# Staging the experts' gate and up weights by DMA, four places deep, in a cross-attention and mixture-of-experts kernel

## The chip, the core and the metric

The kernel runs on one core of one Trainium2 chip. The metric is the device time of one execution in microseconds (us), the median of three runs. The core has these engines: PE (TensorE, matrix products, with its weight loads shown apart as PEld), ACT (ScalarE), DVE (VectorE), POOL (GpSimd) and SP (SyncE, which here only issues DMAs). Each engine takes its instructions in order, and they are tied to each other by semaphores that the program waits on by hand. Sixteen DMA engines carry out the transfers that SP, ACT and POOL issue.

## The reference

16 sequences of 512 rows of 256 numbers pass through one layer of two parts:

```
x = x + attention(layernorm(x), ctx)     # 1601 context rows, only the 32 largest scores of a row kept
x = x + ffn(layernorm(x))                # shared feed-forward + 16 experts, the best 2 for each row

# the expert e, for the rows that chose it:  silu(x @ Wg[e]) * (x @ Wu[e]) @ Wd[e], times its gate
# Wg, Wu: 16 x 256 x 128,  Wd: 16 x 128 x 256, all float32
```

## The kernel before

The kernel has three parts in time, which share their buffers.

The first, up to about 1110 us, is attention, sequence by sequence and row tile by row tile (64 tiles of 128 rows). During it the second layernorm and the routing of each sequence are made too, and POOL scatters every row (`xn2`, two buffers of four tiles) by an indirect DMA to two places in the DRAM tensor `expert_in`, one for each chosen expert. At the end a plan is made: the experts' rows are cut into `MT` = 144 tiles of 128 rows; `tile_row` has the first row of each tile, and `tile_expert` its expert.

The second part, the expert loop, is what the change touches. SP loads the rows of tile i (128 x 256 float32, 128 KB) into one of `RING` = 8 places of `xin` (`load_rows`, L493 to L495): it reads `tile_row[i]` from SBUF into a register (`value_load`), works out the address, and issues one DMA. The first eight are written out (L497); the rest are in a loop of 17 bodies of eight (L507 to L511), each after a wait until PE has turned the tile that had the place before (`s_eturn`, L510). PE's `estep(i)` (L1570) does, in this order: gate and up products of tile i - 2 (four products of 128 x 128 with 128 x 128, L1583, shown as eight matmul records), the two transposes of tile i (L1595), and the down product of tile i - 3 (L1602). ACT copies the turned rows out of PSUM (`xinT`, L1010), makes the tanh (L1006), copies the result to SBUF (L1023) and issues its store (L1015). DVE makes silu times up in two steps (L1268, L1271).

The gate and up weights of all experts lie in SBUF: `Wgu0_sb` in `work`, `Wgu1_sb` in `mem` (one for each half of the 256 input columns). PE does not read them where they lie. The matrix of the tile's expert is first copied to `staged`, a small buffer at a fixed address with two places (in `xn`). In the kernel before POOL does this (`stage`, L740 to L748): wait until the gate and up product of tile i - 2 is done (`s_gu`), read `tile_expert[i]` into a register, and make two copies of 128 x 256 float32. PE waits for both by `s_staged` (L1578). The down weights are read by PE itself, with an address from a register (`know`, L1564).

Before the loop SP waits for the scatters (`s_scat`), for 16 DMAs that write rows of zeros behind each expert's rows (`zero_pads`, half of them issued by SP, half by ACT, L400), and for the plan (L487 to L491). POOL waits for the plan, for the late weight loads (`s_late`) and for `s_rowc`. DVE starts a last piece of the plan (L1250) once the first copy is made (`s_staged`, L1248), and then its own `estep`.

The third part is the shared feed-forward. PE runs it back to back; POOL gathers the experts' results by 128 indirect DMAs (L769), the first after the last store of the expert loop has landed (L761); DVE adds them up, and SP stores the output.

Of the kernel before, what the change touches and what calls it, by code (L numbers as in the profile page):

```python
# [18 lines left out]
TPB = 4  # L19
# [20 lines left out]
def since(v, first):  # L40

    return not isinstance(v, int) or v >= first


def live(v, lag, n):

    return not isinstance(v, int) or 0 <= v - lag < n


def xattn_moe_kernel(nc, x, ctx_1024, Wq, bq, Wk, bk, Wv, bv, Wo, bo, Wr, Wg, Wu, Wd, Sg, Su, Sd, out):  # L50
    B, T, D = x.shape
    S = ctx_1024.shape[1]
    E, _, F = Wg.shape
    FS = Sg.shape[1]
    DC = D // P
# [10 lines left out]
    MT = 2 * NT + E  # L66
    RING = 8
# [35 lines left out]
    with ExitStack() as ctx:  # L103
        def sb(name, shape, dt=F32):
            return ctx.enter_context(nc.sbuf_tensor(name, shape, dt))
# [4 lines left out]
        def sem(name):  # L110
            return ctx.enter_context(nc.semaphore(name))
# [15 lines left out]
        xn = sb("xn", [P, TPB, D])  # L127
        xn2 = sb("xn2", [P, 2, TPB, D])
# [76 lines left out]
        LATE_LOADS = 2 * 2 * DC + 2  # L205
# [3 lines left out]
        TILES_PLANNED = TILES_MADE + 2  # L209
# [8 lines left out]
        def reuse(of, n):  # L218
            at[0] += n
            assert at[0] <= of.shape[1]  # L220
            return of[:, at[0] - n:at[0]]
# [24 lines left out]
        Wgu_sb = [Wgu0_sb, Wgu1_sb]  # L246
        xinT = qT[:].rearrange("p c t -> p (c t)")[:, 0:2 * D].rearrange("p (q c n) -> p q c n", q=2, c=DC)
        etanh, ehid = (xnT[:, 0, 0:2 * P].rearrange("p (q n) -> p q n", q=2),
                       xnT[:, 0, 2 * P:4 * P].rearrange("p (q n) -> p q n", q=2))
        staged = xn[:].rearrange("p (q c) f -> p q (c f)", q=2).rearrange("p q (c f) -> p q c f", c=DC)  # L250
        flat_probT = probT[:].rearrange("p c n -> p (c n)")
        at[0] = 0
        iota_t = reuse(flat_probT, TC)
# [1 line left out]
        tile_row, tile_expert = (reuse(flat_probT, MT).bitcast(I32) for _ in range(2))  # L255
# [9 lines left out]
        s_late = sem("late_weights_loaded")  # L265
# [28 lines left out]
        s_rowc = sem("row_constant_step")  # L294
# [16 lines left out]
        s_scat = [sem(f"rows_scattered{i}") for i in range(2)]  # L311

        s_held = {k: sem(f"held_{k}") for k in ("pool", "dve", "act")}

        s_count = sem("counts_summed")
        s_plan = sem("plan_step")
# [4 lines left out]
        s_ein = [sem(f"expert_rows_loaded{i}") for i in range(RING)]  # L321
        s_eturn = sem("expert_rows_turned")
        s_eturnc = sem("expert_rows_copied")
        s_staged = sem("expert_gate_up_staged")
        s_gu = sem("gate_up_done")
        s_eact = sem("expert_tanh")
        s_eh = sem("expert_hidden_step")
# [23 lines left out]
        NP = B // 2  # L351
        LEAD = 2

        def walk(eng, step, turn=None):
            for t in range(LEAD * PAIR):
                step(t, t // TPB, t % TPB, t // TPB % 2)
            if turn:

                first, per = turn.n, 2 * BATCH_TURNS
                odd = first % 2  # L360
            with eng.Fori(LEAD, NP - 1) as p:
                if turn:
                    turn.at(p * per + (first - odd - LEAD * per), odd)
                for j in range(PAIR):
                    step(p * PAIR + j, p * 2 + j // TPB, j % TPB, j // TPB)
                assert turn is None or turn.n == per + odd
            if turn:
                turn.at((NP - 1 - LEAD) * per + first - odd, odd)
            for t in range(NT - PAIR, NT + 2 * TPB):
                step(t, t // TPB, t % TPB, t // TPB % 2)  # L370
# [33 lines left out]
        def _(sp):  # L404
# [88 lines left out]
            def load_rows(i, r):  # L493
                row = sp.value_load(tile_row[0:1, bass.ds(i, 1)], min_val=0, max_val=(E - 1) * EROWS + B * T)
                sp.dma_start(xin[:, r, :], expert_in[bass.ds(row, P), :]).then_inc(s_ein[r], 16)  # L495

            for i in range(RING):  # L497
                load_rows(i, i)

            def load_kept(b, q):  # L500
# [5 lines left out]
                load_kept(b, b)  # L506
            with sp.Fori(1, MT // RING) as p:  # L507
                for r in range(RING):

                    sp.wait_ge(s_eturn, p * RING + (r + 1 - RING))  # L510
                    load_rows(p * RING + r, r)  # L511

            def finish(b, q):
                if live(b, -2, B):
                    sp.wait_ge(s_sgu, b * 2 + 2)
                    load_kept(b + 2, q)
                if live(b, 1, B):
                    sp.wait_ge(s_final, b * (2 * TPB))
                    sp.dma_start(out_t[:, bass.ds(b * TPB - TPB, TPB), :], res[:, bass.ds(b * TPB - TPB, TPB), :]).then_inc(s_out, 16)
# [15 lines left out]
        def _(pool):  # L535
# [200 lines left out]
                if j == 3 and live(b, -1, B):  # L736
                    row_constants(b + 1, (par + 1) % 2)
            walk(pool, step)

            def stage(i, q):  # L740

                if since(i, 2):

                    pool.wait_ge(s_gu, i - 1)
                pool.sem_inc(s_held["pool"], 1)
                e = pool.value_load(tile_expert[0:1, bass.ds(i, 1)], min_val=0, max_val=E - 1)
                for k in range(DC):
                    nc.gpsimd.tensor_copy(staged[:, q, k, :], Wgu_sb[k][:, bass.ds(e, 1), :]).then_inc(s_staged, 1)  # L748

            pool.wait_ge(s_plan, TILES_PLANNED)  # L750
            pool.wait_ge(s_late, LATE_LOADS * 16)
            pool.wait_ge(s_rowc, B * 2)
            for i in range(RING):
                stage(i, i % 2)
            with pool.Fori(1, MT // RING) as p:
                for r in range(RING):
                    stage(p * RING + r, r % 2)


            for r in range(RING):  # L760
                pool.wait_ge(s_ystore[r], MT // RING * 16)  # L761
# [283 lines left out]
        def _(dve):  # L1045
# [170 lines left out]
            n, a = 1, 0  # L1216
            while n < E:
                then(nc.vector.tensor_copy(incl[1 - a][:, 0:n], incl[a][:, 0:n]))
                then(nc.vector.tensor_tensor(incl[1 - a][:, n:E], incl[a][:, n:E], incl[a][:, 0:E - n], ALU.add))
                n, a = 2 * n, 1 - a  # L1220
# [24 lines left out]
            then(nc.vector.tensor_copy(shift_step[:, 0:1], shift[:, 0:1]))  # L1245
            then(nc.vector.tensor_tensor(shift_step[:, 1:E], shift[:, 1:E], shift[:, 0:E - 1], ALU.subtract))

            dve.wait_ge(s_staged, 1)  # L1248
            flat_slot, flat_yrow = slot[:].rearrange("p t k -> p (t k)"), yrow_i.rearrange("p t k -> p (t k)")
            then(nc.vector.tensor_tensor(shifted, flat_slot[:, :, None].to_broadcast([P, 2 * NT, E]),  # L1250
                                         ebase[:, None, :].to_broadcast([P, 2 * NT, E]), ALU.is_ge))
# [84 lines left out]
        def _(pe):  # L1336
            pe.wait_ge(s_const, 11)
            def product(to, terms):
                for n, (lhsT, rhs) in enumerate(terms):
                    mm = pe.matmul(to, lhsT, rhs, start=(n == 0), stop=(n == len(terms) - 1))  # L1340
                return mm
# [222 lines left out]
            def know(i, r, lag):  # L1564

                if live(i, lag, MT) and r - lag not in expert:
                    expert[r - lag] = pe.value_load(tile_expert[0:1, bass.ds(i - lag, 1)], min_val=0, max_val=E - 1)


            def estep(i, r):  # L1570
                if r == 0:

                    expert.clear()
                    know(i, r, 3)
                if live(i, 2, MT):
                    q = r % 2
                    pe.wait_ge(s_eturnc, i - 1)
                    pe.wait_ge(s_staged, i * 2 - 2)  # L1578
                    if since(i, 4):

                        pe.wait_ge(s_eh, i * 2 - 6)

                    for w in range(2):  # L1583
                        mm = product(guP[q][:, w * P:(w + 1) * P],
                                     [(staged[:, q, k, w * F:(w + 1) * F], xinT[:, q, k, :]) for k in range(DC)])
                    mm.then_inc(s_gu, 1)

                if r < BODY - 1:
                    know(i + 1, r + 1, 3)
                if live(i, 0, MT):  # L1590
                    pe.wait_ge(s_ein[r % RING], (i - r % RING) * 2 + 16)
                    if since(i, 2):
                        pe.wait_ge(s_eturnc, i - 1)
                    for c in range(DC):
                        mm = pe.transpose(turnP[r % 2][:, c * P:(c + 1) * P], xin[:, r % RING, c * P:(c + 1) * P], ident[:])  # L1595
                    mm.then_inc(s_eturn, 1)
                if live(i, 3, MT):
                    q = (r - 3) % 2
                    pe.wait_ge(s_eh, i * 2 - 4)
                    if since(i, 5):  # L1600
                        pe.wait_ge(s_y, i - 4)
                    product(yP[q][:, 0:D], [(ehid[:, q, :], Wd_sb[:, bass.ds(expert[r - 3], 1), :])]).then_inc(s_ydone, 1)  # L1602


            for i in range(MT + 6):
                estep(i, i % BODY)
# [64 lines left out]
```

## Time and profile before

| | |
|---|---|
| median of three runs | 1533.53 us (1530.01 to 1533.58) |
| the profiled execution | 1532.53 us, its span 1530.8 us |
| busy, share of the span | DVE 80%, PEld 76%, ACT 57%, POOL 54% (PE: below) |
| DMA | 143.18 MB in the span, mean 94 GB/s |
| DMA issues of the expert loop | 144 row loads by SP, 144 stores by ACT, 128 KB each |

The profile is of one execution. A busy time counts what an engine computes; register, branch and semaphore instructions and the issuing of DMAs are not in it, and are looked up on the engine's queue (SPq, POOLq, ACTq). A row of the timeline gives the start, the duration, the engine, the line, the operation with what it writes and reads, and, in brackets, how long the engine was idle before it and what ended that. DMA share is the mean busy share of the 16 DMA engines in a stretch, PEclk the granted clock of PE, 1.00 being 2.4 GHz and 0.50 being 1.2 GHz. Buffers are shown by the tensor in which they lie: `staged` is `xn`, `xinT` is `qT`, the hidden values are `xnT`, `xin` and `Wgu1_sb` are `mem`, `Wgu0_sb` is `work`, the plan's tables are `probT`.

### The profile page before, as it was taken

How to read it: one execution, taken by the hardware profiler on the slowest of the kernel's cores; microseconds unless marked ns; L12 is line 12 of the kernel's file. 1: busy time of each engine (PE TensorE's matmuls, PEld its weight loads, DVE VectorE, ACT ScalarE, POOL GpSimd, SP SyncE). 2: the span in 40 equal slices, each digit the busy share in tenths (PEclk: the TensorE clock that was granted, in tenths of full speed). 3: DMA queues.
4: the chain of work that ended last, by engine and by line, in shares of the span. 5: the costliest groups of instructions: out<-in, count | busy, mean ns of one | idle time of the engine just before them, and what ended most of it. 6: DMA issues, size and time to landing. Idle time of an engine off the chain costs nothing.

```text
span 1530.8 us, 31253 instructions
## 1 busy us (share of the span) xinstructions
PE 1457.7 (95%) x8853; PEld 1166.5 (76%) x8853; DVE 1231.7 (80%) x1933; ACT 876.1 (57%) x1815; POOL 820.9 (54%) x1193
## 2 busy tenths in 40 slices
PE   7799999999999999999999999998669999999997
PEld 4577878787787877878777787887659999965664
DVE  2999999999999999999999999999443333347777
ACT  3566676767667676666767767664336565531110
POOL 3325355556455565555556455564754444457776
PEclk9999999999999999999999999999779999999999
DMA  6001202112031111302112030111665555536665
GB/s 189 1 1 44 71 11 89 49 51 87 14 99 42 58 57 43 99 16 85 48 52 78 23 99 29 58 42 56 193 202 178 173 169 169 169 124 206 201 199 168
DMA packets 116224, 143.18 MB, mean 94 GB/s; under 512 B 10807, under 2 KB 103790, under 8 KB 116078
## 3 DMA queue, kind: packets, MB, share of 16 engines
q1 hardware_dynamic: 81838, 87.86, 18.6%
q0 software_dynamic: 12352, 33.59, 6.9%
q10 hardware_dynamic: 21888, 19.93, 3.9%
q8 instruction: 74, 1.21, 0.4%
q14 instruction: 72, 0.59, 0.1%
HBM read 86.81 MB, written 54.53 MB: 92 GB/s over the span
## 4 chain that ended last, share of the span: by engine, by line
PE 61%; issue 20%; DVE 14%; ACT 2%; POOL 1%; DMA 1%; SPq 1%; DVEq 1%; POOLq 0%; ACTq 0%
PE scoreP L1340 26%; PE pvP L1445 12%; PE outP L1340 6%; PE turnP L1340 5%; DVE work L1177 4%; PE pvP L1340 4%; PE turnP L1390 3%; DVE work L1188 3%; DVE best L1183 2%; PE turnP L1439 2%; PE turnP L1595 2%; DVE work L1142 2%; PE turnP L1397 1%; ACT memT L792 1%; ACT work L887 1%
## 5 line engine op out<-in xcount | busy, mean ns | idle before, releaser
L1445 PE MATMUL pvP<-probT,mem 128*128 128x128 f32 (+1 forms) x3328 | 427.8, 277 | 0.2
L1445 PEld LDWEIGHTS pvP<-probT,mem 128*128 128x128 f32 (+1 forms) x3328 | 404.7, 193 | 5.4 <-issue 2.0
L1183 DVE MAX8 best<-work 128x8 f32<-128x1601 f32 x192 | 350.1, 1823 | 14.2 <-DVE work L1177 5.3
L1340 PE MATMUL scoreP<-memT,qT 128*128 128x512 f32 (+1 forms) x1024 | 356.0, 500 | 0.8 <-ACT work L887 0.8
L634 POOL TENSOR_TENSOR work<-work 128x1024 f32<-128x1024 f32 (+1 forms) x128 | 220.2, 1741 | 225.9 <-ACT work L926 224.3
L1340 PEld LDWEIGHTS scoreP<-memT,qT 128*128 128x128 f32 x1024 | 188.9, 189 | 145.4 <-issue 123.2
L1188 DVE MATCH_REPLACE8 work<-best,work 128x1601 f32<-128x1601 f32 x128 | 231.8, 1811 | 0.8 <-issue 0.8
L915 ACT ACTIVATE probT<-turnP 128x512 f32<-128x512 f32 (+1 forms) x256 | 124.7, 514 | 101.5 <-PE turnP L1439 101.5
L1340 PEld LDWEIGHTS scoreP<-qT,xn 128*128 128x128 f32 x1152 | 152.4, 194 | 9.5 <-ACT qT L1010 1.8
L1340 PE MATMUL scoreP<-qT,xn 128*128 128x128 f32 x1152 | 153.9, 277 | 0.4
L1268 DVE SCALAR_TENSOR_TENSOR xnT<-xnT,scoreP 128x128 f32<-128x128 f32 x144 | 41.5, 288 | 138.3 <-ACT xnT L1006 138.3
L769 POOL DMA_INDIRECT work<-expert_out,gidx x128 | 126.0, 985 | 47.9 <-issue 46.8
L626 POOL DMA_INDIRECT expert_in<-xn,slot_i x128 | 126.1, 985 | 47.4 <-issue 32.4
L1163 DVE MAX8 best<-work 128x8 f32<-128x1601 f32 x64 | 116.0, 1812 | 37.0 <-ACT work L887 36.6
L1439 PE MATMUL turnP<-ident,work 128*128 128x128 f32 (+1 forms) x832 | 124.8, 277 | 11.6 <-issue 7.6
L884 ACT ACTIVATE work<-scoreP,rowc 128x1024 f32<-128x1024 f32 x64 | 71.3, 1114 | 99.2 <-PE scoreP L1340 92.9
L748 POOL COPY xn<-work 128x256 f32 x144 | 59.8, 415 | 121.0 <-issue 82.9
L1439 PEld LDWEIGHTS turnP<-ident,work 128*128 128x128 f32 (+1 forms) x832 | 100.7, 143 | 22.1 <-issue 8.1
L1142 DVE MATCH_REPLACE8 work<-best,work 128x1601 f32<-128x1601 f32 x64 | 115.9, 1811 | 0.0
L1177 DVE MATCH_REPLACE8 work<-best,work 128x1601 f32<-128x1601 f32 x64 | 115.9, 1811 | 0.0
L1340 PE MATMUL scoreP<-memT,Sgu_sb 128*128 128x512 f32 x256 | 112.5, 592 | 0.0
L926 ACT ACTIVATE work<-work,negmax 128x1601 f32<-128x1601 f32 x64 | 103.6, 1619 | 10.8 <-DVE work L1142 10.8
(175 smaller groups left out, 2165.7 us busy)
## 6 DMA issues: line engine op xcount, KB each, us to landing
mem<-in_ctx_dram SPq DMA_DIRECT2D x16, 1536.0 KB
mem<-expert_in SPq DMA_DIRECT2D x144, 128.0 KB, 2.1
expert_out<-work ACTq DMA_DIRECT2D x144, 128.0 KB, 1.8
res<-in_x_dram SPq DMA_DIRECT2D x16, 512.0 KB, 4.3
kept<-xn2T SPq DMA_DIRECT2D x16, 512.0 KB, 3.0
memT<-kept SPq DMA_DIRECT2D x16, 512.0 KB, 3.7
out_dram<-res SPq DMA_DIRECT2D x15, 512.0 KB, 3.3
expert_in<-xn,slot_i POOLq DMA_INDIRECT x128, 2.4
```

The source lines that it names most:

```text
L626: nc.gpsimd.indirect_dma_start(out=expert_in[:, :], out_offset=bass.IndirectOffsetOnAxis(ap=slot_i[:, q, n, k:k + 1], axis=0), in_=xn2[:, ...
L634: nc.gpsimd.tensor_tensor(prob[:, a:z], prob[:, a:z], rest[:, j % 2, a:z], ALU.subtract).then_inc(s_masked, 1)
L769: nc.gpsimd.indirect_dma_start(out=gath[:, h * TPB + r, k, :], out_offset=None, in_=expert_out[:, :], in_offset=bass.IndirectOffsetOnAxis( ...
L915: nc.scalar.activation(probT[0:r, g[0]:g[-1] + 1, :], src[0:r, 0:len(g) * P].rearrange("p (c n) -> p c n", n=P), ACT.Copy).then_inc(s_turn ...
L1142: nc.vector.match_replace(rest[:, q, :], best[:, q, 8 * ROUNDS - 8:8 * ROUNDS], rest[:, q, :], GONE).then_inc(s_last, 1)
L1163: nc.vector.max(best[:, q, 0:8], score[:, q, :]).then_inc(s_topk, 1)
L1177: nc.vector.match_replace(rest[:, q, :], best[:, q, 0:8], score[:, q, :], GONE).then_inc(s_topk, 1)
L1183: nc.vector.max(b8, rest[:, q, :]).then_inc(s_topk, 1)
L1188: nc.vector.match_replace(rest[:, q, :], b8, rest[:, q, :], GONE).then_inc(s_topk, 1)
L1340: mm = pe.matmul(to, lhsT, rhs, start=(n == 0), stop=(n == len(terms) - 1))
L1439: mm = pe.transpose(to[0:rows(c), n * P:(n + 1) * P], prob[:, c * P:c * P + rows(c)], ident[:])
L1445: mm = pe.matmul(pvP[:, h * P:(h + 1) * P], mem[0:rows(c), mq, c, h * P:(h + 1) * P], probT[0:rows(c), c, :], start=(c == 0), stop=(c == S ...
```

## The change

`staged` gets four places in `xn2` in place of two in `xn`. POOL's `stage` and its loop are gone. SP has a `stage` of its own: a wait until the gate and up product of tile i - 4 is done, a `value_load` of `tile_expert[i]`, and two DMAs from SBUF to SBUF of 128 KB each. It is put among SP's row loads: `row 0, stage 0, row 1, stage 1, ..., stage 3, row 4, row 5, row 6, row 7`, then, in the loop, the stage of tile i - 4 ahead of the wait and the load of row tile i, and four stages behind the loop. There is a semaphore for each place, counted by 16 for each DMA, and PE's wait and its operand follow that. As `xn2` is the source of the scatters, DVE's wait (L1248) is now for the scatters themselves.

```
-        staged = xn[:]...                       # two places
+        STAGES = 2 * TPB // DC                  # four
+        staged = xn2[:].rearrange("p a (q c) f -> p (a q) c f", c=DC)

 SP:
+            def stage(i, q):
+                if since(i, STAGES):
+                    sp.wait_ge(s_gu, i - (STAGES - 1))
+                e = sp.value_load(tile_expert[0:1, bass.ds(i, 1)], min_val=0, max_val=E - 1)
+                for k in range(DC):
+                    sp.dma_start(staged[:, q, k, :], Wgu_sb[k][:, bass.ds(e, 1), :].rearrange("p a f -> p (a f)")).then_inc(s_staged[q], 16)
+
+            load_rows(0, 0)
+            sp.wait_ge(s_late, LATE_LOADS * 16)
+            for i in range(STAGES):
+                stage(i, i)
+                load_rows(i + 1, i + 1)
-            for i in range(RING):
+            for i in range(STAGES + 1, RING):
                 load_rows(i, i)
...
             with sp.Fori(1, MT // RING) as p:
                 for r in range(RING):
+                    stage(p * RING + (r - STAGES), r % STAGES)
                     sp.wait_ge(s_eturn, p * RING + (r + 1 - RING))
                     load_rows(p * RING + r, r)
+            for i in range(MT - STAGES, MT):
+                stage(i, i % STAGES)

 POOL:
-            def stage(i, q): ...                # wait s_gu, value_load, two tensor_copy
-            pool.wait_ge(s_plan, TILES_PLANNED)
-            pool.wait_ge(s_late, LATE_LOADS * 16)
-            pool.wait_ge(s_rowc, B * 2)
-            for i in range(RING):
-                stage(i, i % 2)
-            with pool.Fori(1, MT // RING) as p:
-                for r in range(RING):
-                    stage(p * RING + r, r % 2)

 DVE:
-            dve.wait_ge(s_staged, 1)
+            for q in range(2):
+                dve.wait_ge(s_scat[q], NP * TPB * 2 * 16 + 16)

 PE:
-                    pe.wait_ge(s_staged, i * 2 - 2)
+                    w = (r - 2) % STAGES
+                    pe.wait_ge(s_staged[w], (i - 2 - w) // STAGES * 32 + 32)
...
-                                     [(staged[:, q, k, w * F:(w + 1) * F], xinT[:, q, k, :]) for k in range(DC)])
+                                     [(staged[:, (r - 2) % STAGES, k, w * F:(w + 1) * F], xinT[:, q, k, :]) for k in range(DC)])
```

## Rows read from the trace of the kernel before

**Rows 1.** The page: PE in 40 slices, the granted clock, the chain by engine.

```profile
PE   7799999999999999999999999998669999999997
PEclk9999999999999999999999999999779999999999
PE 61%; issue 20%; DVE 14%; ACT 2%; POOL 1%; DMA 1%; SPq 1%; DVEq 1%; POOLq 0%; ACTq 0%
```

**Rows 2.** Busy time by stretch, expert loop: PE, PEld, DVE, ACT, POOL, PEclk, DMA share, GB/s.

```profile
1225.00:1245.00 20.00, 19.92 (x154) 18.84 (x153) 7.13 (x25) 11.77 (x38) 9.66 (x26) 1.00 0.54 170
```

**Rows 3.** Timeline of one tile in the expert loop.

```profile
1243.67 1.05 PE L1340 MATMUL scoreP<-qT,xn 128*128 128x128 f32 x8
...
1244.06 0.40 POOL L748 COPY xn<-work 128x256 f32 x1 [0.80 <-issue]
...
1244.57 0.38 PE L1595 MATMUL turnP<-ident,mem 128*128 128x128 f32 x2
...
1244.78 0.60 PE L1340 MATMUL outP<-memT,xnT 128*128 x2
...
1245.22 0.50 PE L1340 MATMUL scoreP<-qT,xn 128*128 128x128 f32 x3
```

**Rows 4.** Timeline of SP's queue, from the first row load to the loop.

```profile
1123.13 0.36 SPq L495 DMA_DIRECT2D mem<-expert_in  x1
1124.26 0.36 SPq L495 DMA_DIRECT2D mem<-expert_in  x1
...
1130.87 0.34 SPq L495 DMA_DIRECT2D mem<-expert_in  x1
...
1133.16 0.35 SPq L495 DMA_DIRECT2D mem<-expert_in  x1
```

**Rows 5.** Timeline of SP's queue, in the loop.

```profile
1152.45 0.35 SPq L495 DMA_DIRECT2D mem<-expert_in  x1
1153.72 0.34 SPq L495 DMA_DIRECT2D mem<-expert_in  x1
1154.89 0.34 SPq L495 DMA_DIRECT2D mem<-expert_in  x1
1156.57 0.34 SPq L495 DMA_DIRECT2D mem<-expert_in  x1
1157.85 0.34 SPq L495 DMA_DIRECT2D mem<-expert_in  x1
```

**Rows 6.** Timeline of SP's queue, DMAs issued one behind the other (zero rows).

```profile
1111.85 0.85 SPq L400 DMA_DIRECT2D expert_in<-mem  x2
...
1112.89 0.34 SPq L400 DMA_DIRECT2D expert_in<-mem  x1
...
1118.69 0.68 SPq L400 DMA_DIRECT2D expert_in<-mem  x1
```

**Rows 7.** SP's instructions of L494 and L495: durations ns min/median/max.

```profile
L494 SPq TENSOR_LOAD <-probT x144: 263/270/599, 1122.4 to 1337.3; - x144
L495 SPq DMA_DIRECT2D mem<-expert_in x144: 337/338/1069, 1123.1 to 1338.0; - x144
```

**Rows 8.** Waits of SP's queue: total us, times, longest.

```profile
SPq L494 <- PE turnP L1595: 23.8, 82, 0.5
```

**Rows 9.** DMA issues between 1110 and 1320 us: KB each, median us to landing.

```profile
mem<-expert_in SPq DMA_DIRECT2D x132, 128.0 KB, 2.1
```

**Rows 10.** Busy time by stretch, columns as in Rows 2.

```profile
44.00:48.00 4.00, 2.90 (x11) 1.64 (x9) 3.85 (x3) 0.41 (x2) 0.00 (x0) 1.00 0.00 0
48.00:52.00 4.00, 0.00 (x0) 0.00 (x0) 4.00 (x6) 1.60 (x2) 0.00 (x0) 0.99 0.00 0
52.00:56.00 4.00, 1.45 (x7) 1.48 (x8) 3.71 (x4) 3.94 (x8) 3.90 (x3) 0.50 0.00 0
1104.00:1108.00 4.00, 1.26 (x6) 1.15 (x6) 0.58 (x3) 0.22 (x1) 3.16 (x7) 0.50 1.05 363
```

**Rows 11.** Timeline, start of the expert loop.

```profile
1121.77 2.37 DVE L1252 TENSOR_TENSOR work<-work 128x2048 f32<-128x2048 f32 x1
...
1126.83 1.92 PE L1340 MATMUL scoreP<-qT,xn 128*128 128x128 f32 x8
...
1129.16 0.29 DVE L1268 SCALAR_TENSOR_TENSOR xnT<-xnT,scoreP 128x128 f32<-128x128 f32 x1 [5.02 <-ACT xnT L1006]
```

**Rows 12.** Timeline, end of the expert loop: last gate and up product, first gather.

```profile
1351.49 1.06 PE L1340 MATMUL scoreP<-qT,xn 128*128 128x128 f32 x8
...
1358.03 1.01 POOL L769 DMA_INDIRECT work<-expert_out,gidx  x1 [7.14 <-issue]
```

More of the change, by code:

```diff
@@ L249, in xattn_moe_kernel @@
                        xnT[:, 0, 2 * P:4 * P].rearrange("p (q n) -> p q n", q=2))
-        staged = xn[:].rearrange("p (q c) f -> p q (c f)", q=2).rearrange("p q (c f) -> p q c f", c=DC)
+        STAGES = 2 * TPB // DC
+        staged = xn2[:].rearrange("p a (q c) f -> p (a q) c f", c=DC)
         flat_probT = probT[:].rearrange("p c n -> p (c n)")
@@ L323, in xattn_moe_kernel @@
         s_eturnc = sem("expert_rows_copied")
-        s_staged = sem("expert_gate_up_staged")
+        s_staged = [sem(f"expert_gate_up_staged{i}") for i in range(2 * TPB // DC)]
         s_gu = sem("gate_up_done")
@@ L738, in _ @@
             walk(pool, step)
[L740 to L748, printed above, removed]
-            pool.wait_ge(s_plan, TILES_PLANNED)
-            pool.wait_ge(s_late, LATE_LOADS * 16)
-            pool.wait_ge(s_rowc, B * 2)
-            for i in range(RING):
-                stage(i, i % 2)
-            with pool.Fori(1, MT // RING) as p:
-                for r in range(RING):
-                    stage(p * RING + r, r % 2)
             for r in range(RING):
```

## The prediction

> **What bounds the kernel now.** I read the page's slices first. PE is at nine tenths in nearly every slice, and the chain that ended last goes over PE for 61% [rows 1]. The reader should see that the dip to 8, 6, 6 is the passage from attention to the expert loop, and that behind it PE is full again. So I read the expert loop alone, in stretches of 20 us: PE is busy 19.92 of 20 us at the full clock, POOL 9.66, and the DMA engines have a share of 0.54 at 170 GB/s [rows 2]. PE is the bound there and POOL is not. The timeline of one tile says the same from near by: gate and up products start at 1243.67 and again at 1245.22, one tile in 1.55 us, and PE goes from them to the transposes and the down product without a gap; POOL's copies of 0.40 us start after an idle time [rows 3]. The work that the change takes away is thus hidden already, and what counts is where it is put. That is SP's queue, which the page does not count as busy at all. So the third view is the queue's own timeline: how long SP takes from one row load to the next when it waits for nothing.
>
> **What a row load costs SP.** Before the loop the eight loads wait for nothing: the first is issued at 1123.13, the second at 1124.26, the eighth at 1130.87, so 7.74 / 7 = 1.10 us each [rows 4]. Of this 0.27 is the read of the table into a register and 0.34 the DMA's issue [rows 7]; the rest is address work and gaps. In the loop, wait values and indices are worked out from the loop's counter as well. The shortest distances, which come back there body after body, are 1.27 for most loads, 1.17 for one, 1.68 where the loop turns (1154.89 to 1156.57), then 1.28 [rows 5]. I take them as free of waiting: a body of eight costs 6 x 1.27 + 1.17 + 1.68 = 10.5 us, 1.31 a tile. Against a tile time of 1.55 SP is thus taken for 85% already; its waits for PE come to only 23.8 us in all [rows 8].
>
> **What the change adds to SP.** `stage` is the same sequence (computed wait, table read, address, DMA) and a second DMA behind the first. DMAs behind each other, with addresses in registers, start 0.52 us apart: three from 1111.85 to 1112.89 [rows 6]. So a stage costs 1.10 + 0.52 = 1.62 us where it is written out, and 1.27 + 0.52 = 1.79 us in the loop.
> - Bounds of a tile in the loop (stage and row load). From below: nothing of the loop's arithmetic is a cost, so 1.10 + 1.10, and the second DMA costs its issue alone, 0.34 [rows 4, 7]: 2.54 us. From above: each of the two staging DMAs, from SBUF to SBUF, which the trace has none of, takes 0.68 to issue, as the slowest of the row writes did [rows 6], in place of 0.34: 3.10 + 0.68 = 3.78 us. I take 3.10, because the rows that it is made of are SP's own, for DMAs of the same 128 KB.
>
> **The sum.** A body of eight tiles: 10.5 + 8 x 1.79 = 24.8 us, 3.10 a tile, twice PE's 1.55. PE must wait for SP at every tile, and the places in `xin` and `staged` don't help, since SP is slower on the whole and not by fits. In order of time:
> - First row load at 1123.13, as before, since the waits ahead of it stay (the late weights' wait is behind it, and their last load is in by then).
> - Seven more loads, 7.74, and four stages at 1.62, 6.5: the eighth row load at 1137.4.
> - From the eighth load to the loop's first it was 2.29, with two loads of kept rows [rows 4]; less the row load of 1.3 that I count in the body: the loop begins at 1138.4.
> - 17 bodies at 24.8: 421.6, up to 1560.0. Then four stages at 1.62, 6.5: 1566.5, the last DMA being issued at 1566.1.
> - Landing 2.1 after issue [rows 9]: 1568.2. The last gate and up product starts then; it was at 1351.49 [rows 12]. The difference is 216.7 us.
> - Behind it all is as before: down product, last store, its landing, then POOL's gathers, which began at 1358.03 [rows 12] with the store as their condition, so they move by the same amount.
>
> The profiled execution took 1532.5 us; 1532.5 + 216.7 = 1749. The median of the runs shown is 1.0 above it, so I say 1750 us.
>
> **Edits that cost nothing.** POOL's 288 copies go (about 0.8 us a tile [rows 3]): they were hidden by PE, and are off the path. DVE's new wait: its piece of the plan ended near 1124.1 and the first step that another engine needs came at 1129.16 with 5.02 us of idle time before it [rows 11]; the scatters must be in before SP's first row load at 1123.13 in any case, so DVE ends the two pieces (2.4 us each) by 1128, ahead of need; without that cover it would be 3 to 4 us once. The stage's new wait stands ahead of the row load of the tile four on, and so of everything on SP; but it asks for a product four tiles back, some 12 us at this pace, and lets through at once. The DMA engines: four transfers of 128 KB in 3.10 us are 169 GB/s, as now [rows 2].
>
> **PE's clock.** PE will be busy 1.55 of 3.10 us. In the trace the clock stays at 2.4 GHz through a stretch with 2.90 of 4 us busy, and falls to 1.2 GHz only behind one with none [rows 10]. At the low level the eight gate and up records take 1.92 against 1.05 us [rows 3, 11]; a whole tile of 1.55 would be at most 3.1, again SP's pace. So I put nothing in the sum for it; if it is low to the end, the last tile and the start of the third part are late by 3 to 5 us.
>
> **Rivals.**
> - *A: issuing is free, and the transfers are hidden.* SP would stay ahead of PE, for instance if most of its 1.27 us were a wait that the profile doesn't show. Then it is the DMA engines or PE. Two transfers take 0.54 x 1.55 = 0.84 us of all 16 engines now [rows 2]; four would take 1.67 a tile, 0.12 over PE's, or 17 us in all: 1550. At the 363 GB/s that the trace has at its best [rows 10] four take 0.52 MB / 363 = 1.44 us, below PE's, and the time stays at 1533. This is the case that ends as not slower; it decides if SP's stage and row load come under 1.55 us together. Against it stand the 1.10 us of [rows 4], with nothing to wait for. The Trainium skill (DMA: Bandwidth & Descriptors, "Issuing engines are not separate DMA queues") says that the time to initiate a DMA "is usually small relative to the DMA itself", which leads here; by it, and the 435 GB/s of SBUF's ports in the same page ("Where 436 GB/s comes from"), four transfers take 1.2 us, an estimate, and nothing changes. The trace does not bear it out: 1.10 us on SP stand against 0.42 us of the 16 engines for each transfer. Chance 0.04.
> - *B: SP is the bound but cheap,* 2.54 to 2.8 us a tile: the loop's extra 0.17 is waiting and register work lies beside the DMA issue. 140 tiles at 0.3 to 0.56 less: 1671 to 1708. For it: in the loop SP never runs for long without PE at its heels, so its own pace is read from short stretches. Chance 0.17.
> - *C: SP is the bound and its DMAs are held,* because three DMAs a tile on one queue fill it; 3.4 to 3.78 us a tile, 42 to 95 us more: 1792 to 1845. For it: the 0.68 of [rows 6] and the 1.07 maximum of [rows 7]. Against it: both are single rows, and the load on the DMA engines per us does not grow. Chance 0.09.
> - The forecast, 2.8 to 3.4 us a tile, 1708 to 1792: chance 0.70.
>
> **How the numbers follow.** The likeliest case gives 1750. The range of 1695 to 1795 takes in the forecast's own and the upper half of B; outside are the rest of B, most of C and A. A measurement of this kernel can tell 0.3% (4.6 us) from no change. Faster by more than that has no mechanism here but an unseen one, 0.01; within 0.3% is A with hidden transfers, 0.03; slower is all else, 0.96.
>
> **What would show it.** Right: in the expert loop PE busy near 10 of 20 us, waiting at the gate and up products for DMAs that write `xn`; SP's queue without waits; row loads 3.1 us apart, the two staging DMAs 0.52 apart; DMA share near 0.55; the last gate and up product near 1568; the parts before 1122 us and behind the loop unchanged in length. Wrong: SP waiting for PE (A); row loads under 2.8 us apart (B); issues of staging DMAs well over 0.34 (C); a tile time over SP's own with the clock at 1.2 GHz.

## The result, and the profile after

The changed kernel takes 1784.24 us (median of four runs, 1782.58 to 1786.56) against 1532.51 us: a ratio of 1.165, 95% interval 1.162 to 1.167, 252 us slower. The forecast was 1750 us, in a range of 1695 to 1795. The profiled execution took 1786.56 us.

The page of the changed kernel (busy tenths in 40 slices of 44.6 us, then the chain by engine):

```profile
PE   7799999999999999999999986456665665669997
...
PEclk9999999999999999999999997699889999999999
...
PE 47%; issue 30%; DVE 12%; POOL 6%; ACT 3%; ACTq 1%; DMA 1%; DVEq 1%; SPq 1%; POOLq 0%
```

Against [rows 1] the nines of the expert loop have become fives and sixes, and the chain has 30% of its length in "issue" where it had 20%. "Issue" is time in which an engine waits for nothing that the profile shows. The expert loop in a stretch of 20 us (PE, PEld, DVE, ACT, POOL, PEclk, DMA share, GB/s), and PE's waits between 1160 and 1560 us:

```profile
1225.00:1245.00 20.00, 11.03 (x66) 9.02 (x65) 3.44 (x12) 5.42 (x18) 0.00 (x0) 0.91 0.48 152
...
PE scoreP L1338 <- issue: 156.3, 94, 3.3
```

PE is busy 11 of 20 us where it was 19.92 [rows 2]; POOL does nothing; the DMA engines are no busier than before, 0.48 against 0.54, though a tile now has twice the bytes: four transfers of 128 KB, in twice the time. PE waits in front of the gate and up products, the ones that need the staged weights. That the row says "issue" and not "DMA" must not mislead: look at what PE waits in front of, then at the queue that feeds it.

SP's queue in the loop, one tile and the start of the next (L497 is the row load, L505 the staging DMAs):

```profile
1307.45 0.36 SPq L497 DMA_DIRECT2D mem<-expert_in  x1
1308.68 0.50 SPq L505 DMA_DIRECT2D xn<-work  x1
1309.29 0.53 SPq L505 DMA_DIRECT2D xn<-mem  x1
1310.67 0.36 SPq L497 DMA_DIRECT2D mem<-expert_in  x1
```

A tile takes 3.22 us here (1.23 + 0.61 + 1.38), where a row load came after 1.27 in [rows 5]. Over a body of eight it is 26.7 us, 3.33 a tile. The instructions of L505 and L497 with their durations in ns (min/median/max) and first and last start, and SP's waits between 1110 and 1620 us:

```profile
L505 SPq DMA_DIRECT2D xn<-work x144: 493/500/597, 1125.7 to 1602.1; - x144
L505 SPq DMA_DIRECT2D xn<-mem x144: 513/533/545, 1126.4 to 1602.7; - x144
L497 SPq DMA_DIRECT2D mem<-expert_in x144: 351/359/1318, 1124.6 to 1595.1; - x144
...
SPq L516 <- PE scoreP L1338: 11.8, 1, 11.8
SPq L492 <- DMA expert_in<-mem: 3.0, 1, 3.0
```

SP waits for nobody inside the loop: its 23.8 us of waits for PE [rows 8] are gone (L492 is ahead of the loop, L516 behind it). The staging DMAs take 0.50 and 0.53 us to issue, the row loads 0.36. Start and end of the loop in the timeline:

```profile
1123.08 2.29 DVE L1248 TENSOR_TENSOR work<-slot,ebase 128x2048 f32<-128x2048 f32 x1 [5.45 <-DMA expert_in<-xn,slot_i]
1124.63 0.36 SPq L497 DMA_DIRECT2D mem<-expert_in  x1
1125.40 2.29 DVE L1250 TENSOR_TENSOR work<-work 128x2048 f32<-128x2048 f32 x1
...
1602.75 0.53 SPq L505 DMA_DIRECT2D xn<-mem  x1
1605.31 1.05 PE L1338 MATMUL scoreP<-qT,xn 128*128 128x128 f32 x8
1611.86 1.00 POOL L766 DMA_INDIRECT work<-expert_out,gidx  x1 [491.62 <-issue]
```

The last gate and up product starts at 1605.31, 253.8 us later than in [rows 12], and the first gather at 1611.86, 253.8 later as well. The two profiled executions differ by 254.0. So the whole loss lies between 1123 us and the last gate and up product. The part before it is 1.5 us longer (first row load at 1124.63 and not at 1123.13), and the part behind it has its old length.

### The profile page after: what moved, and what is told of

Same layout as the page of the kernel before. It is cut to its first block, busy times and chain, and to the rows that moved or that the text cites. A ratio compares the mean times of both kernels' runs of the same rounds, so it can differ in the third digit from the quotient of the medians.

```text
span 1784.8 us, 30953 instructions
## 1 busy us (share of the span) xinstructions
PE 1521.8 (85%) x8853; PEld 1188.5 (67%) x8853; DVE 1231.2 (69%) x1933; ACT 878.6 (49%) x1815; POOL 710.0 (40%) x904
## 4 chain that ended last, share of the span: by engine, by line
PE 47%; issue 30%; DVE 12%; POOL 6%; ACT 3%; ACTq 1%; DMA 1%; DVEq 1%; SPq 1%; POOLq 0%
PE scoreP L1338 21%; PE pvP L1443 11%; POOL work L766 5%; PE turnP L1338 4%; DVE work L1174 3%; PE outP L1338 3%; PE turnP L1388 3%; DVE work L1185 2%; PE turnP L1437 2%; DVE best L1180 2%; ACT qT L1007 2%; DVE work L1139 1%; PE pvP L1338 1%; PE turnP L1594 1%; PE turnP L1395 1%
## 5 line engine op out<-in xcount | busy, mean ns | idle before, releaser
L1180 DVE MAX8 best<-work 128x8 f32<-128x1601 f32 x192 | 350.0, 1823 | 14.2 <-DVE work L1174 5.0
L1338 PE MATMUL scoreP<-qT,xn 128*128 128x128 f32 x1152 | 183.5, 309 | 187.1 <-issue 182.8
L1338 PEld LDWEIGHTS scoreP<-qT,xn 128*128 128x128 f32 x1152 | 163.6, 217 | 236.8 <-issue 219.6
L1003 ACT ACTIVATE xnT<-scoreP 128x128 f32<-128x128 f32 x144 | 39.9, 277 | 309.3 <-PE scoreP L1338 309.3
```

What stands on the lines that cost most here:

```text
L1180: nc.vector.max(b8, rest[:, q, :]).then_inc(s_topk, 1)
```

## The experiments

The theory: SP's sequencer, the sum of what it takes to wait, read the table, work out addresses and issue three DMAs, sets the tile (S). Its rivals: the doubled traffic or the landings (T), and, for the 34 us that the forecast missed, PE at its low clock (C; this is not the prediction's case C, which comes up under the run from DRAM). The runs with reads alone, with one DMA, with no table read and the two on POOL's queue are one execution each; two executions of one of these kernels were from 1 to 11 us apart, so differences of some 10 us are not to be leaned on. For an average tile I use the row loads' first and last start, divided by 143: 3.29 us in the changed kernel.

**Wait and table read alone.** The kernel before, with

```
+            def look(i):
+                if since(i, 4):
+                    sp.wait_ge(s_gu, i - 3)
+                sp.value_load(tile_expert[0:1, bass.ds(i, 1)], min_val=0, max_val=E - 1)
...                                             # called where the changed kernel calls stage
```

> The kernel before (POOL still copies the weights), with only the wait and the table read of each stage put into SP's queue at the changed kernel's places; no staging DMA. Theory S (the time that SP's sequencer takes sets the tile): from the changed kernel's queue, row DMA 0.36 us, wait and read up to the next DMA 0.87, the row load's own prelude 0.85, and 0.11 for the turns of the loop, 2.19 us a tile in place of 1.54, so 1532 + 136 x 0.65 = about 1620 us. Theory T (the added transfers load the DMA engines, and PE waits for landings): no transfer is added, so 1533 us, and SP waits for PE as before.

Measured: 1589.2 us. SP's queue:

```profile
1254.14 0.33 SPq L495 DMA_DIRECT2D mem<-expert_in  x1
1256.02 0.33 SPq L495 DMA_DIRECT2D mem<-expert_in  x1
1257.90 0.33 SPq L495 DMA_DIRECT2D mem<-expert_in  x1
...
L495 SPq DMA_DIRECT2D mem<-expert_in x144: 332/333/360, 1124.2 to 1403.9; - x144
```

With not one transfer more, the kernel is 57 us slower: SP needs 1.88 us a tile, 1.96 on average (279.7 / 143), and is over PE's 1.54. T is out as an account of this part. S gave too much, 1620: I had put wait and read at 0.87 us. The likely reason is that the 1.23 from a row load to the first staging DMA has that DMA's address work in it too; this run doesn't show it by itself. Wait and read are 1.96 - 1.31 = 0.65 us a tile by the averages, and 1.88 - 1.27 = 0.61 by the common distances.

**One staging DMA in place of two.**

```
-                for k in range(DC):
+                for k in range(1):
```

> The changed kernel with only the first of the two staging DMAs; PE reads the staged half twice (the half of Wgu1 is left out). Theory S: 0.61 us less on SP for each of 140 tiles, 85 us, so about 1699 us, row loads 2.7 us apart. Theory T: three transfers where there were four, a tile of 3.33 x 3/4 = 2.5 us, about 1670 us.

Measured: 1687.9 us, 96 us less, 0.67 us for each of 144 tiles (0.61 was expected). SP's row loads and the one staging DMA:

```profile
1302.12 0.34 SPq L497 DMA_DIRECT2D mem<-expert_in  x1
1303.41 0.50 SPq L505 DMA_DIRECT2D xn<-work  x1
1304.76 0.34 SPq L497 DMA_DIRECT2D mem<-expert_in  x1
...
L497 SPq DMA_DIRECT2D mem<-expert_in x144: 333/341/837, 1124.6 to 1498.1; - x144
```

The row loads are 373.5 / 143 = 2.61 us apart, 0.68 less than in the changed kernel. The time lies 11 us from S's number and 18 from T's, too near to both, so this run sizes the second DMA and decides nothing.

**Half the bytes, the same issues.**

```
-                    sp.dma_start(staged[:, q, k, :], Wgu_sb[k][:, bass.ds(e, 1), :]...
+                    sp.dma_start(staged[:, q, k, 0:F], Wgu_sb[k][:, bass.ds(e, 1), 0:F]...
```

> The changed kernel with both staging DMAs at half their bytes (the 128 gate columns only, 64 KB each; PE uses them for the up product too, so the up weights are left out). The number of issues is unchanged. Theory S: the same issues, so 1784 us within 5, and staging DMAs still take 0.50 and 0.53 us to issue. Theory T: the traffic of a tile falls by a quarter, from 0.52 to 0.39 MB, and the tile with it, 3.33 to 2.5 us: about 1670 us.

Measured: 1787.2 us (1784.9 and 1789.4), ratio to the kernel before 1.166 (1.162 to 1.170), the changed kernel's own. The instructions of L505:

```profile
L505 SPq DMA_DIRECT2D xn<-work x144: 494/500/596, 1124.9 to 1605.3; - x144
L505 SPq DMA_DIRECT2D xn<-mem x144: 514/534/1795, 1125.6 to 1605.9; - x144
```

A quarter of the traffic is gone and nothing moves; PE's clock was 0.97 from 1200 to 1300 us, where the changed kernel had 0.88, and that moves nothing either. This decides against T: on SP's queue the price is not by the byte. All these DMAs have 128 rows, so whether it is by the DMA or by its rows is not shown.

**The same DMAs from DRAM.**

```
+                    sp.dma_start(staged[:, q, k, :], Wd[bass.ds(e, 1), :, :].rearrange("a p f -> p (a f)")).then_inc(s_staged[q], 16)
```

> The changed kernel with the same two DMAs of 128 KB at the same places, but from DRAM (the expert's down matrix, same shape, so the weights used are the wrong ones) in place of SBUF. The row loads, from DRAM, take 0.36 us to issue, and the staging DMAs from SBUF 0.50 and 0.53. Theory S with the source as the reason of the longer issue: 0.36 for both, 0.31 us less a tile, 43 us, about 1741 us. If what is issued after another DMA is slow whatever its source: 1784 us. Theory T: not faster than 1784 us, as the bytes stay and the source is slower.

Measured: 1745.6 us (1745.1 and 1746.1), ratio 1.139 (1.136 to 1.142). L505 and SP's queue:

```profile
L505 SPq DMA_DIRECT2D xn<-in_L_ffn_Wd_dram x288: 332/362/1157, 1125.6 to 1560.0; - x144
...
1307.08 0.34 SPq L497 DMA_DIRECT2D mem<-expert_in  x1
1308.69 0.38 SPq L505 DMA_DIRECT2D xn<-in_L_ffn_Wd_dram  x1
1309.92 0.33 SPq L497 DMA_DIRECT2D mem<-expert_in  x1
```

With a DRAM source the issue is 0.33 to 0.38 us, as for the row loads, and the time falls by 38.6 us. (The 2.84 us between the row loads shown is one of the shortest; they are 3.00 apart on average, 0.29 less than in the changed kernel.) ACT's stores, from SBUF to DRAM, took 0.34 too, and so did most of SP's own writes of zero rows [rows 6]; so it is not the source in SBUF that costs, but both ends in SBUF. Why that is so in the queue these runs don't show. The run also decides against the prediction's case C, that DMAs are held because three of them a tile fill one queue: here there are three on the same queue, and they issue in 0.33 to 0.38 us.

**The same DMAs by POOL's queue.** `stage` with all that it holds is moved word for word from SP to POOL, which runs it ahead of its gathers; SP has its row loads alone.

> The changed kernel with the same two staging DMAs a tile issued by POOL's queue in place of SP's (wait, table read, two DMAs); SP has its row loads alone, as before the change. Theory S: what sets the tile is the queue that issues, so SP is back under PE's 1.54 us, and POOL's queue sets it. Its indirect DMAs are 1.27 us apart; two of these and 0.6 for wait and read are 3.1 us a tile, 1755 us; if a direct DMA is as cheap there as on SP (0.61), 1.8 us and about 1570 us. Theory T (the transfers themselves): as the changed kernel, 1784 us.

Measured: 1595.8 us. The staging DMAs on POOL, the busy times from 1200 to 1380 us, and DMA issues with KB and median us to landing:

```profile
1303.03 0.54 POOL L751 DMA_DIRECT2D xn<-work  x1 [1.17 <-PE scoreP L1340]
1303.56 0.54 POOL L751 DMA_DIRECT2D xn<-mem  x1
1304.82 0.54 POOL L751 DMA_DIRECT2D xn<-work  x1 [0.72 <-PE scoreP L1340]
...
1200.00:1380.00 180.00, 156.28 (x1063) 134.78 (x1062) 50.53 (x176) 84.56 (x267) 95.25 (x178) 0.97 0.81 261
...
xn<-mem POOLq DMA_DIRECT2D x115, 128.0 KB, 2.9
mem<-expert_in SPq DMA_DIRECT2D x115, 128.0 KB, 2.7
```

The transfers are all there, at 261 GB/s where the changed kernel had some 157, and 188 of the 252 us are back. So three quarters of the loss was not the DMAs but the queue that they, with their wait and read, were put on: 3.29 us a tile on SP alone, 1.93 when two queues share the work (by the row loads; the 1.98 of the next expectation is from the kernel's time). The expectation at 3.1 us a tile, from the indirect DMAs' 1.27, was wrong; a direct DMA takes POOL 0.54.

**The same with half the bytes.** It asks what holds POOL's version above PE's 1.54.

> The kernel in which POOL issues the staging DMAs, with both at half their bytes (gate columns only, 64 KB each; the up weights are left out). With full bytes it had a tile of 1.98 us, the DMA engines at a share of 0.81 and landings at 2.6 to 2.9 us. If POOL's queue sets that tile (two issues of 0.54, read and wait): unchanged, about 1596 us, as halving the bytes changed nothing for SP's queue. If the transfers do (they come up against the rate of the DMA engines once the issue no longer holds them back): the tile falls to between 1.54 and 1.75 us, 1535 to 1563 us, with landings back near 2.1 us.

Measured: 1580.5 us, between the two expectations. POOL's queue and the busy times:

```profile
1314.54 0.53 POOL L751 DMA_DIRECT2D xn<-mem  x1
1315.80 0.53 POOL L751 DMA_DIRECT2D xn<-work  x1 [0.72 <-issue]
1316.33 0.53 POOL L751 DMA_DIRECT2D xn<-mem  x1
1317.59 0.53 POOL L751 DMA_DIRECT2D xn<-work  x1 [0.73 <-issue]
...
1200.00:1380.00 180.00, 156.90 (x1116) 136.47 (x1115) 53.81 (x188) 87.77 (x281) 99.82 (x188) 0.99 0.66 206
```

POOL's period is 1.79 us (two issues and 0.72 of wait, read and address) again and again. With one of 1.72 and a longer one, mostly 2.2 to 2.3, where its loop turns, a body is some 14.7 us, 1.84 a tile; (1.84 - 1.54) x 144 = 43 us is nearly all of the 46 by which this kernel is above the one before, so the queue sets the tile here too. The other 15 of the 63 us go with the bytes; with all of them, landings are at 2.6 to 2.9 us, with half of the staging bytes at 2.1 to 2.3, against 2.1 in [rows 9]. It is one execution each, so the 15 is rough.

**PE kept busier.**

```
+                    for _ in range(2):
+                        product(guP[q][:, 2 * P:4 * P], [(ident[:], Cvo[:, 0, :])])
```

> The changed kernel with two more products of 128 x 256 a tile on PE, behind the wait for the staged weights, into a part of PSUM that nobody reads. PE's own work in a tile goes from 1.54 to 2.4 us at the full clock, still under SP's 3.33. Theory S: PE's clock and its spare time have no part in the time: 1784 us within 6, with the granted clock nearer to 1.00 than the 0.9 of the changed kernel. Rival theory C (what the tile lost to the forecast is PE at 1.2 GHz for part of the loop): the clock rises and the time falls by up to the 35 us that the forecast missed; or, if PE's work is on the path, the time grows by 0.86 us a tile, 120 us.

Measured: 1791.3 us (1786.0 and 1796.5), ratio 1.169 (1.165 to 1.172). From 1200 to 1300 us, the changed kernel first, then this one:

```profile
1200.00:1300.00 100.00, 62.48 (x360) 51.78 (x360) 16.99 (x60) 28.72 (x89) 0.00 (x0) 0.88 0.49 157
```

```profile
1200.00:1300.00 100.00, 78.55 (x480) 65.06 (x479) 17.24 (x60) 28.36 (x90) 0.00 (x0) 1.00 0.50 159
```

The granted clock goes from 0.88 to 1.00 here (from 0.91 to 0.97 over 1200 to 1500 us) and the time does not fall. C is out: the low clock was real, and the time did not hang on it. That the time is 2 to 12 us higher in the two runs is not explained.

**No table read.** Every tile takes expert 5's weights, from a fixed address; wait and DMAs stay.

> The changed kernel with the stage's table read left out: every tile uses expert 5's weights, at a fixed address; the wait and the two DMAs stay. Theory S, with the price that the run with reads alone gave (a tile of SP 1.98 us with wait and read, 1.31 without): at most 0.67 us less a tile, some 0.55 with the wait left in: 1784 - 140 x 0.55 = about 1705 us, staging DMAs still at 0.50 and 0.53 or less. If the DMA issues hide the register work: 1784 us.

Measured: 1684.9 us, 0.69 us less a tile; expected was 0.55. SP's queue:

```profile
1301.97 0.33 SPq L497 DMA_DIRECT2D mem<-expert_in  x1
1302.41 0.47 SPq L504 DMA_DIRECT2D xn<-work  x1
1302.93 0.59 SPq L504 DMA_DIRECT2D xn<-mem  x1
```

From the row load to the first staging DMA it is 0.44 us where it was 1.23. The read and the address work that follows from it are nearly all of what `stage` costs beside its DMAs, and the issue of a DMA hides none of it. That the second DMA takes 0.59 and not the 0.53 or less that was expected is not explained.

**Depth alone.** The kernel before with four places in `xn2` and POOL's copies up to four tiles ahead.

> The kernel before with one part of the change alone: four places in xn2 and POOL's copies up to four tiles ahead, still by POOL. Theory S: PE sets the tile at 1.54 us in both, POOL's copies were ready in time, so the same time as before, within 0.3%. If POOL's copies were late for PE at places that the profile doesn't name, up to 1% faster.

Measured: 1533.45 us (median of eleven runs) against 1532.42, ratio 1.0005 (0.9996 to 1.0014). The deeper buffer is worth nothing, since POOL's copies were in time with two places. Weights that are staged earlier have nothing to gain, and none of these kernels is ahead of the kernel before.

## Why the prediction was right, and where its size was off

- **What bounds the kernel before (PE, the weights' copies hidden):** right. The run with depth alone shows that even a stage that comes earlier gives nothing.
- **What bounds it after (SP's sequencer):** right, by four runs: reads alone cost 57 us, half the bytes nothing, a DRAM source takes off 38.6, another queue 188.
- **SP's own pace from short stretches, 1.31 us a tile:** borne out. Case B held that it has waits in it, for a tile of 2.54 to 2.8 us. SP waits for nobody in the changed kernel, and its common tile is 3.22. With one staging DMA there are two sequences of wait, read, address and DMA in a tile, and the commonest distance of its row loads, 2.54, is twice 1.27.
- **The second DMA at 0.52 us:** the term that was too small. The forecast took the issue time of the row loads, 0.34, because the trace had no DMA from SBUF to SBUF; it is 0.50 and 0.53, the two start 0.61 apart, and taking the second away gives back 0.67 us a tile. The common tile is 3.22 and not 1.27 + 1.79 = 3.06, which over 17 bodies of eight makes 22 of the 37 us between 253.8 and the 216.7 of the sum.
- **The first DMA with its wait and read, at 1.27 us:** right on the whole, by two errors that cancel, which is luck. Its issue is 0.50 and not 0.34; the rest was put at 1.27 - 0.34 = 0.93, as in a row load, and wait and read alone are 0.61 to 0.65. So it is in part luck too that the kernel with the DRAM source, whose issues have nearly the forecast's price, comes out at 1745.6 beside the forecast's 1750: its common tile is 2.91 us, not 3.06.
- **Where the loop turns:** the turn itself is as put in, 3.67 us against the common 3.22 (medians of the distances between row loads). But a body is 26.7 us, and 8 x 3.22 and the turn make only 26.2; the other 0.5 are single tiles that are some tenths longer. With the 0.1 that the forecast took off for one short tile of a body this is the other 10 us of the 32 that the 17 bodies are over the sum. Why these tiles are longer stays open.
- **The remaining 5 us:** the loop starts later (first row load at 1124.63 and not 1123.13; 16.2 us to the eighth and not 14.2), and the last four stages are 1.93 apart and not 1.62.
- **Signs and range:** the sign that the prediction gave for its case C, staging issues well over 0.34 us, came true; C's mechanism did not, by the run from DRAM, and the average tile of the loop, 3.33, stayed just under the 3.4 at which C began. The 3.4 had no working of its own, so that the measured 1784 lies inside 1695 to 1795, by 11 us, owes something to luck.
- **Rival A (issue free, transfers hidden or 17 us):** wrong on SP. The sentence of the Trainium skill (DMA: Bandwidth & Descriptors, "Issuing engines are not separate DMA queues") that the time to initiate a DMA "is usually small relative to the DMA itself" led to it, and here the measurement decides against it: 0.50 and 0.53 us of issue, with 0.65 for wait and read, against the 0.42 us that the 16 engines need for a transfer of this size. What the same section of the Trainium skill says of several issuers, that they save the issuing time and no more, fits: that saving is the 188 us. On POOL's queue, where the issue held less back, the 15 us that go with the bytes may be A's 1.67 us for four transfers coming into view; that is argued, not shown.
- **DVE's new wait, POOL's idle time:** as forecast, free. DVE ended its pieces at 1127.7 and PE's first gate and up product came at 1130.5. Its 0.8 us of copies a tile that POOL lost gave nothing back.
- **PE's clock:** missed, without a price. I read from [rows 10] that it would stay at 2.4 GHz; in the loop it is at 0.74 to 1.00 in stretches of 20 us, with a gate and up product of 1.58 us for its eight records at 1326.06, behind an idle time of 2.83 us. A tile at 1.2 GHz is still within SP's 3.3.

## What to carry to other kernels

An engine's sequencer has a sum of its own that no busy share shows: add up, by tile, its waits, register reads, address work and DMA issues, and compare it with the bound of the loop before anything is moved there. Find the pace of the queue in a stretch where it waits for nothing, and price a DMA by the row with the same two ends. Work that is hidden on an idle engine is worth nothing when it is moved, and if it must be DMAs, they are better on the idle engine's queue than on the one that already feeds the loop.

## What was not expected of the hardware

- A DMA from SBUF to SBUF takes SP 0.50 to 0.53 us to issue (0.47 and 0.59 from a fixed address); with DRAM at one end it is 0.33 to 0.38. Halving 128 KB to 64 KB does not change the 0.50 and 0.53.
- On POOL a direct DMA of 128 KB takes 0.54 us, where its indirect DMAs took 0.99 and 0.30 between them.
- A second table read beside the first, with its wait, costs SP about 0.65 us a tile, and nothing that it issues hides it.
- PE's clock was at 1.2 GHz for parts of the changed kernel's loop (a mean of 0.88 from 1200 to 1300 us), in which PE worked in pieces of about 2 us with waits of up to 3.3 us between them. In the kernel before it had stayed at 2.4 GHz through shorter waits [rows 10].
